# Graph attention with thresholded softmax: four equal row blocks, masks as the stationary operand

### What does this kernel compute?

```python
h = x @ W                                              # 8192 x 128
e = leaky_relu((h @ a_src)[:, None] + (h @ a_dst)[None, :], 0.2)
valid = (adj > 0) & (h.sum(axis=1) != 0)[None, :]
att = where(valid, softmax(where(valid, e, -1e9), axis=1), 0)
L = valid.sum(axis=1)
attention = where(att >= 1e-4, att, 0) * L[:, None]
attention = where((att.max(axis=1) > 1e-4)[:, None], attention, 0)
out = layernorm(x + elu(h + attention @ h))
```

### Which lines change?

Rows go in four blocks of 256, in 32 units of 2,048 mask bytes per partition. The mask codes are read as fp8e5 alone. In the main product the masks are the stationary operand and the high and low parts of both scaled copies of h the moving one, 256 columns each, so each 128-row tile accumulates in rows and needs no turning back. d, s and z are made as rows by matmuls with a 32-column stationary operand and turned by VectorE. The test s+d > 0 is made for 512 rows (two blocks) at once, in halves of four 128-node chunks, of which VectorE takes 6 and ScalarE 26. Five of the 16 product groups (three before) are ScalarE's; the low parts move from GpSimd to VectorE. x is loaded ahead of all adjacency. The row-wise end goes tile by tile. Every engine's order is written out.

```diff
...
-BLOCKS = (384, 384, 256)
+BLOCKS = (256, 256, 256, 256)
...
+UNIT = 2048
+CHU = tuple(UNIT // b for b in BLOCKS)
...
+H_ON_ACT = (1, 2, 3, 4, 5, 6, 7, 8, 9, 10, 11, 12, 13, 14, 15)
+PRODUCTS_ON_ACT = (2, 5, 7, 9, 12)
+
+H_FOUR = 6
+
+DVE_HALVES = (3, 4, 6, 8, 10, 13)
...
+            load_x(0)
+            sp.dma_start(W_sb[:], W).then_inc(w_loaded, 16)
+            for q in range(1, 8):
...
+            def rows_of_d(q):
+
+                pe.wait_ge(xT_loaded[q], 16)
+                wait(pe, d_out, q - 1)
+                piece = xT_all[:, q * XP:(q + 1) * XP].rearrange("p (c g i) -> p g c i", g=4, i=32)
+                for g in range(4):
+                    last = nc.tensor.matmul(d_rows[q % 2][g * 32:(g + 1) * 32, 0:PER * 32], wa_wide[:], piece[:, g],
+                                            start=True, stop=True, tile_position=(0, g * 32))
+                last.then_inc(d_made, 1)
+
...
+            def main(n, u, t):
...
+                for i, c in enumerate(chunks_of(k)):
+                    for side, masks in ((B_SIDE, masks_of(k)), (D_SIDE, by_chunk(T2[:, k % RT], k))):
+                        first = u == 0 and i == 0 and side == B_SIDE
+                        last = nc.tensor.matmul(acc_of(j)[:, side * 2 * F:(side + 1) * 2 * F],
+                                                masks[:, i, t * P:(t + 1) * P].bitcast(fp8e5), moving[:, c, side, :],
+                                                start=first, stop=(u == NU[n] - 1 and i == CHU[n] - 1),
+                                                skip_group_check=True)
...
+                for c in range(first, first + HALF):
+                    last = nc.scalar.activation(C_pair[pair][:, c, :].bitcast(fp8), s_rows[pair][:], ACT.Relu, scale=BIG,
+                                                bias=tab[:, c, COL_BIG:COL_BIG + 1], saturate=False)
+                last.then_inc(upper_act, 1)
...
+                    for side in (D_SIDE, B_SIDE):
+                        for c in range(QUAD):
+                            k = p * QUAD + c
+                            last = nc.scalar.activation(WBD[:, k, side, :], h4[:, c, :], ACT.Copy,
+                                                        scale=DB[:, side, k:k + 1])
+                else:
+                    last = nc.scalar.copy(h_home(p), h4)
+                last.then_inc(h_copied_act, 1)
...
+            def turn_d(q):
+                dve.wait_ge(d_made, q + 1)
+                vec.transpose(turned[:, q % 2].rearrange("p c i -> p (c i)"), d_rows[q % 2][:, 0:PER * 32]
+                              ).then_inc(d_out, 1)
+                dve.wait_ge(d_out, q + 1)
+                vec.tensor_copy(tab[:, q * PER:(q + 1) * PER, :], turned[:, q % 2, :, 0:NW]).then_inc(d_turned, 1)
...
+            def products(p):
+                wait_copies(dve, p + 1)
+                cols = slice(p * QUAD, (p + 1) * QUAD)
+                h4 = h_home(p).unsqueeze(2).to_broadcast([P, QUAD, 2, F])
+                factor = DB[:, :, cols].rearrange("p s c -> p c s").unsqueeze(3).to_broadcast([P, QUAD, 2, F])
+                vec.tensor_tensor(WBD[:, cols], h4, factor, ALU.mult).then_inc(products_made, 1)
+
+            def lows(p):
+                if p in PRODUCTS_ON_ACT:
+                    dve.wait_ge(h_copied_act, copies_before(p + 1, True))
+                else:
+                    dve.wait_ge(products_made, products_before(p + 1))
+                cols = slice(p * QUAD, (p + 1) * QUAD)
+                vec.tensor_tensor(halves[:, cols, :, :, LOW], WBD[:, cols], halves[:, cols, :, :, HIGH],
+                                  ALU.subtract).then_inc(low_dve, 1)
...
-                for T, branch in ((T1, UPPER), (T2, LOWER)):
-                    last = vec.scalar_tensor_tensor(words(used(T[:, m % RT, :], m)), words(masks_of(m)), branch * WORD,
-                                                    words(used(above[:, m % NA, :], m)), ALU.bitwise_and, ALU.bitwise_and)
-                last.then_inc(t_done, 1)
...
+            def cut_masks(k):
+                dve.wait_ge(above_ready, k + 1)
+                vec.tensor_tensor(words(masks_of(k)), words(masks_of(k)), words(by_chunk(above[:, k % NA], k)),
+                                  ALU.bitwise_and).then_inc(cut_both, 1)
+
+            def cut_lower_masks(k):
+
+                if k >= RT:
+                    dve.wait_ge(main_done, unit_done(k - RT))
+                dve.wait_ge(cut_both, k + 1)
+                vec.tensor_scalar(words(by_chunk(T2[:, k % RT], k)), words(masks_of(k)), LOWER * WORD, None,
+                                  ALU.bitwise_and).then_inc(cut_lower, 1)
...
+            def sum_acc(j):
+                n = max(b for b in range(NB) if FIRST[b] <= j * P)
+                dve.wait_ge(main_done, main_tiles(n, NU[n] - 1, j - tile_of(n, 0)))
+
+                wait(dve, y_made, j + 1 - RING)
+                vec.tensor_reduce(accS[:, j % RING], acc_of(j)[:].rearrange("p (s f h) -> p s f h", s=2, h=2), AX.X,
+                                  ALU.add).then_inc(acc_summed, 1)
+
+            def scale_upper(j):
+                dve.wait_ge(acc_summed, j + 1)
+
+                wait(dve, neg_made, j + 1 - RING)
+                vec.scalar_tensor_tensor(Y[:, j % RING], accS[:, j % RING, B_SIDE], FA[:, j:j + 1], h_own[:, j, :],
+                                         ALU.mult, ALU.add).then_inc(y_part, 1)
+
+            def scale_lower(j):
+                dve.wait_ge(y_part, j + 1)
+                vec.scalar_tensor_tensor(Y[:, j % RING], accS[:, j % RING, D_SIDE], FC[:, j:j + 1], Y[:, j % RING],
+                                         ALU.mult, ALU.add).then_inc(y_made, 1)
+
...
-            for g in range(NG):
-                wait_products(pool, g + 1)
-                cols = slice(g * CH, (g + 1) * CH)
-                for E, parts in ((WB, WB_parts), (WD, WD_parts)):
-                    last = gp.tensor_tensor(parts[:, cols, :, LOW], E[:, cols, :], parts[:, cols, :, HIGH],
-                                            ALU.subtract)
-                last.then_inc(low_made, 1)
...
```

VectorE's written-out order from the last piece of d to the first cut:

```diff
+            top_of_d()
+            valid_masks(0)
+            test_upper(13)
+            branch_masks(0)
+            arguments()
+            valid_masks(1)
+            valid_masks(2)
+            weights_of_sums()
+            branch_masks(1)
+            branch_masks(2)
+            valid_masks(3)
+            products(0)
+            branch_masks(3)
+            lows(0)
+            valid_masks(4)
+            valid_masks(5)
+            branch_masks(4)
+            branch_masks(5)
+            products(1)
+            products(3)
+            lows(1)
+            lows(2)
+            products(4)
+            valid_masks(6)
+            lows(3)
+            branch_masks(6)
+            lows(4)
+            products(6)
+            lows(5)
+            lows(6)
+            valid_masks(7)
+            valid_masks(8)
+            branch_masks(7)
+            branch_masks(8)
+            valid_masks(9)
+            products(8)
+            branch_masks(9)
+            lows(7)
+            row_factors(0)
+            lows(8)
+            row_thresholds(0)
+            for k in range(10, 13):
+                valid_masks(k)
+            for k in range(10, 13):
+                branch_masks(k)
+            cut_masks(0)
...
```

More of the change, by code:

```diff
@@ L27 @@
 MAXB, MAXT = max(BLOCKS), max(TILES)
+RING = max(2, MAXT)
 OWN = ROWS // P
-CH = 4
+CH = 8
 NG = N // (P * CH)
 NC = N // P
-STEPS = NB * NG
+PAIR = 512
+QUAD = 4
+NQ = NC // QUAD
+UNIT = 2048
+CHU = tuple(UNIT // b for b in BLOCKS)
+NU = tuple(NC // c for c in CHU)
+BASE = tuple(sum(NU[:n]) for n in range(NB))
+UNITS = sum(NU)
+HALF = 4
+NH = NC // HALF
 NADJ = 3
-NV = 3
+NV = 4
 NA = 3
@@ L165, in graph_attention @@
[L165 to L175, removed]
+        bn = sb("bn", [P, RING, 6], fp32)
@@ L262, in wait_products @@
[L262 to L273, removed]
-        def block(k):
[L276 to L280, removed]
@@ L282, in masks_of, with chunks_of @@
-        def masks_of(k):
[L283 to L293, removed]
+        def block(k):
+            n = max(b for b in range(NB) if BASE[b] <= k)
+            return n, k - BASE[n]
+        def chunks_of(k):
+            n, u = block(k)
+            return range(u * CHU[n], (u + 1) * CHU[n])
@@ new lines, in masks_of, with by_chunk, halves_before, half_of @@
+        def masks_of(k):
+            n, _ = block(k)
+            c, at = chunks_of(k), FIRST[n] % PAIR
+            return C_pair[FIRST[n] // PAIR][:, c[0]:c[-1] + 1, at:at + BLOCKS[n]]
+        def by_chunk(buffer, k):
+            return buffer.rearrange("p (c m) -> p c m", m=BLOCKS[block(k)[0]])
+        def halves_before(half, on_dve):
+            return sum((h in DVE_HALVES) == on_dve for h in range(half))
+        def half_of(k):
+            n, _ = block(k)
+            return FIRST[n] // PAIR * NH + -(-(chunks_of(k)[-1] + 1) // HALF)
```

(338 more changed lines are left out.)

926 lines of the change are left out of this document (407 added, 519 removed).

### What did one profiled run look like?

The page is one execution under the profiler, slowest core; times in us unless marked ns, Lnnn a source line. Parts: engine busy times, 40 slices in busy tenths (PEclk is TensorE's granted clock), DMA queues, the critical chain, the costliest instruction groups (busy, mean ns, idle before and its releaser), DMA issues.

```text
span 240.9 us, 4101 instructions; the slowest of 8 cores (235.4 to 240.9 us)
## 1 busy us (share of the span) xinstructions
PE 192.7 (80%) x1448; PEld 126.0 (52%) x1448; DVE 176.4 (73%) x408; ACT 173.0 (72%) x400; POOL 61.8 (26%) x58
## 2 busy tenths in 40 slices
PE   0697672974787469875699999998999999899980
PEld 0687652633654125542245455554555667688860
DVE  0133289999999899999999887389897531866424
ACT  2079909897660799997899198899995736799610
POOL 6000010599996004555300000002120100212101
PEclk9999887596575757999799999999999999999996
DMA  2999959866578878434478644624602000001000
GB/s 73 286 316 317 332 189 297 271 253 205 198 254 241 252 232 319 137 133 140 139 269 322 208 144 156 242 95 143 199 4 60 9 0 0 3 0 35 22 0 23
DMA packets 10804, 39.25 MB, mean 163 GB/s; under 512 B 1184, under 2 KB 3616, under 8 KB 10784
## 3 DMA queue, kind: packets, MB, share of 16 engines
q1 hardware_dynamic: 10784, 39.00, 49.1%
HBM read 38.47 MB, written 0.52 MB: 162 GB/s over the span
## 4 chain that ended last, share of the span: by engine, by line
PE 42%; DVE 24%; DMA 17%; issue 9%; ACT 4%; SPq 3%; DVEq 0%; POOLq 0%; POOL 0%
PE accA L430 19%; PE accC L430 18%; DMA adj<-adj 8%; DMA xT_all<-xT 8%; DVE V L606 6%; DVE T L723 4%; ACT above L510 3%; DVE C L625 3%; PE stat L388 3%; DVE WB L714 2%; DVE WD L715 2%; DVE C L636 2%; SPq L304 2%; DVE E L786 1%; SPq L301 1%
## 5 line engine op out<-in xcount | busy, mean ns | idle before, releaser
L510 ACT ACTIVATE above<-thr,dbig 128x384 fp8e4<-128x384 f32 (+1 forms) x192 | 88.3, 649 | 8.2 <-PE thr L411 5.3
L430 PE MATMUL accA<-T,WB 128*128 128x384 fp8e4 (+1 forms) x384 | 65.8, 316 | 4.4 <-DVE T L723 4.2
L430 PE MATMUL accC<-T,WD 128*128 128x384 fp8e4 (+1 forms) x384 | 65.0, 313 | 0.0
L430 PEld LDWEIGHTS accA<-T,WB 128*128 128x128 bf16 x384 | 35.9, 99 | 27.7 <-issue 10.7
L430 PEld LDWEIGHTS accC<-T,WD 128*128 128x128 bf16 x384 | 38.2, 100 | 19.3 <-issue 2.2
L606 DVE TENSOR_SCALAR V<-adj 128x1536 uint8<-128x1536 int32 (+1 forms) x48 | 46.2, 962 | 0.6 <-DMA adj<-adj 0.6
L723 DVE SCALAR_TENSOR_TENSOR T<-C,above 128x384 uint32<-128x384 uint32 x64 | 33.8, 570 | 10.0 <-ACT above L510 7.0
L871 POOL TENSOR_TENSOR WB<-WB 128x512 bf16<-128x512 f32 x16 | 24.8, 1549 | 35.8 <-DVE WD L715 26.1
L498 ACT ACTIVATE C<-accA,dbig 128x384 fp8e4<-128x384 f32 x64 | 30.8, 713 | 0.0
L636 DVE SCALAR_TENSOR_TENSOR C<-C,V 128x384 uint32<-128x384 uint32 x32 | 29.3, 916 | 0.0
L388 PE MATMUL stat<-C,WE 128*32 128x384 fp8e4 (+1 forms) x256 | 20.3, 425 | 8.8 <-DVE C L636 8.8
(11 more groups left out here) (118 smaller groups left out, 170.2 us busy)
## 6 DMA issues: line engine op xcount, KB each, us to landing
adj<-adj SPq DMA_DIRECT2D x32, 768.0 KB, 5.4
adj<-adj SPq DMA_DIRECT2D x16, 512.0 KB, 3.8
xT_all<-xT SPq DMA_DIRECT2D x8, 512.0 KB, 12.5
E<-x SPq DMA_DIRECT2D x2, 192.0 KB, 11.8
out<-E SPq DMA_DIRECT2D x2, 192.0 KB, 2.6
E<-x SPq DMA_DIRECT2D x1, 128.0 KB, 2.1
out<-E SPq DMA_DIRECT2D x1, 128.0 KB, 1.8
E<-WT SPq DMA_DIRECT2D x1, 64.0 KB, 1.9
```

The costliest lines, as they stand in the source:

```text
L430: last = nc.tensor.matmul(acc[:, 0:BLOCKS[n]], weights[:, g * CH + c, :, part], chunk(masks[:, m % RT, :], m, c).bitcast(fp8), start=(g == ...
L510: last = nc.scalar.activation(chunk(above[:, m % NA, :], m, c).bitcast(fp8), thr[n % 2][:, 0:BLOCKS[n]], ACT.Relu, scale=-BIG, bias=dbig[: ...
```

### How fast was the old version?

| | |
|---|---|
| Median of 3 timed runs (lowest, highest) | 242.51 us (242.03, 242.71) |
| Span of the profiled execution, slowest core (all cores) | 240.9 us (235.4 to 240.9) |
| Busy: TensorE, VectorE, ScalarE, GpSimd | 192.7, 176.4, 173.0, 61.8 us |
| HBM read | 38.47 MB |
| TensorE clock granted, core 0, from 60 to 80 us, from 140 to 160 us | 0.59, 1.00 |

### What did the forecast say?

The wait for block 0's threshold bounds the start, then nearly balanced TensorE, ScalarE and VectorE. First products at 75 us, 124 of work and 10 of losses give 209; with the tail 217 us, range 207 to 229.

### Faster or slower?

The edit saved 6.4% of the run time.

| | before | after |
|---|---|---|
| Median (lowest to highest) | 242.61 us (242.03 to 243.37) | 226.93 us (226.25 to 227.19) |
| Profiled execution: time, span of the slowest core | span 240.9 us | 227.19 us, span 225.3 us |
| Busy TensorE, VectorE, ScalarE, GpSimd | 192.7, 176.4, 173.0, 61.8 us | 170.5, 167.6, 178.4, 14.1 us |
| First cut of a mask, end of the last main matmul | 88.5, 233.1 us | 78.2, 218.9 us |

The changed kernel takes 0.9357 of the time of before (95% interval 0.9328 to 0.9387), 15.7 us less.

A forecast was written before the change was run, and what follows sets the result against it.

The forecast's parts named there:

- x alone ahead brings the maximum of d 8 to 9 us forward: Start: 4 MB of x loaded alone land near 21.5 us, so the maximum of d comes 8 to 9 us earlier.
- VectorE's list up to the threshold takes 45 us: Start: VectorE's work counted up to block 0's threshold gives 45 us, and ScalarE's the same.
- First products near 75 us, 13 earlier: End of the start: block 0's first products come near 75 us, 13 earlier than before.
- Its 8 MB of adjacency for block 0: Start: block 0 needs 8 MB of adjacency instead of 12.6.
- Moving the low parts to VectorE loses the contention: VectorE takes GpSimd's low parts, some 1.1 us for each of 16 groups; its mask step, stretched from 0.55 to 1.39, recovers.
- TensorE's columns cost as before: Main product: 262,144 columns as before, at 0.87 us for eight 256-column matmuls, make 111 us.
- The rival: Main product: unhidden mask loads or low clock make a matmul 0.17 us instead of 0.11, 257 us; slower: 0.04.
- From first product to last: 124 us of work and 10 of losses: Main stretch: TensorE's 111 us plus 10 for sums and 3 for transposes; some 8% lost to waits and low clock.
- ScalarE, counted at 122 us: After first products: 256 tests at 0.37 us make 94 us, plus nine halves at 2.4 and small things, 122.
- VectorE, counted at 110: After first products: VectorE has about 110 us of work.
- Tail of 8 us: End: a tail of 7 to 8 us per tile, lengthened a little by separate tiles and the store.
- its first reason: Start: block 0 cannot be cut or multiplied until its threshold is known; less adjacency and earlier d bring first products forward.

### Why was the prediction right in direction, and 10 us too low?

**Measured cause of the gain.** The change saved 15.7 us (242.6 to 226.9) because it made the wait for block 0's threshold shorter without paying for it with more and narrower operations. Of the 15.6 us between the two spans, 10.3 lie ahead of the first cut (88.5 to 78.2 us), 3.9 between it and the end of the last main matmul (144.6 to 140.7 us), and 1.4 behind that.

The shorter wait alone is no gain. With four 256-row blocks alone the old kernel made its first cut at 77.9 us, and took 253.7 us, 11 more: ScalarE's busy time went from 173.0 to 190.5 us and VectorE's from 176.4 to 187.7, and from the first cut to the last main matmul it took 165.7 us. In the changed kernel, with nearly the same first cut (78.2 us), these sums are 178.4 and 167.6 us, and the way is 140.7.

Three other parts were undone one at a time in the changed kernel. With the tests of s+d made for 256 columns instead of 512 for two blocks at once it took 7.3 us more, with the low parts on GpSimd 9.5, with adjacency loaded between the pieces of x 6.7. Their sum, 23.5 us, is close to the 26.8 us between the old kernel with four blocks and the changed one; that they add up is argued, not shown. The masks as stationary operand, the way d, s and z are made, the cheaper form of the cuts and the tile-wise end were not isolated; TensorE's busy time fell from 192.7 to 170.5 us, and what that brought stays open.

The changed kernel and its four variants follow one timetable from the third block's first lower cut (the second cut of a unit, which makes the mask of the lower branch): 49.2 us to the last lower cut and 16.9 to the end of the span. These are rows of three of them, for the instructions that write T (duration smallest, median and largest in ns; first and last start in us); the changed kernel first.

```profile
L857 DVE TENSOR_SCALAR T<-C x16: 418/424/456, 80.0 to 154.0; 128x512 uint32<-128x512 uint32 x16
L857 DVE TENSOR_SCALAR T<-xT_all x16: 408/426/429, 159.2 to 208.4; 128x512 uint32<-128x512 uint32 x16
```

With adjacency between the pieces of x:

```profile
L859 DVE TENSOR_SCALAR T<-C x16: 418/422/481, 86.6 to 162.6; 128x512 uint32<-128x512 uint32 x16
L859 DVE TENSOR_SCALAR T<-xT_all x16: 409/426/427, 167.6 to 216.8; 128x512 uint32<-128x512 uint32 x16
```

With the low parts on GpSimd:

```profile
L851 DVE TENSOR_SCALAR T<-C x16: 412/420/1076, 81.4 to 163.2; 128x512 uint32<-128x512 uint32 x16
L851 DVE TENSOR_SCALAR T<-xT_all x16: 407/426/429, 168.2 to 217.4; 128x512 uint32<-128x512 uint32 x16
```

With half the adjacency bytes it is 75.7, 152.6 and 201.8 us, with split tests 83.0, 166.3 and 215.5. Everything that these variants cost or save happens ahead of that cut. Behind it, in the changed kernel, TensorE is busy for 58.8 of the 59 us from 160 to 219 us; the cuts wait for ScalarE's tests (17.1 us in 11 waits) and twice for TensorE, and TensorE for nobody.

Step by step:

- *x alone ahead brings the maximum of d 8 to 9 us forward.* It came 7 us earlier, at 26.4 us. With adjacency between the pieces of x again, the maximum in the changed kernel came 7.1 us later and the kernel took 6.7 us more, nearly one for one. In the old kernel x ahead of the adjacency, with VectorE's early masks taken away, brought the maximum only 3.4 us forward, since 64 matmuls for s, d and z set the pace, and the kernel took 3 us more.
- *VectorE's list up to the threshold takes 45 us.* It took 70.4 - 25.7 = 44.7 us. This step held.
- *First products near 75 us, 13 earlier.* They came at 80.5 us, and the first cut 10.3 us earlier; here the sum missed by 5.5 us, of which 4.9 lie behind the threshold. The forecast counted work up to the threshold and one round of tests. (Its 8 MB of adjacency for block 0 are 8.4 MB in the unit of its 12.6.) It passed over the order behind it: masks of units 10, 11 and 12 stand ahead of the first cut, and two of these waited 2.4 us for their transfer. With half the bytes the threshold was known 1.7 us earlier and the first cut came 4.3 us earlier, and the kernel took 220.6 us.
- *Moving the low parts to VectorE loses the contention.* Right: with them on GpSimd VectorE's steps beside it took 1.7 to 2 times as long, and the kernel took 236.4 us. Part of that is no contention: TensorE once waited 4.0 us for GpSimd's result.
- *TensorE's columns cost as before.* Right at full clock: 109 ns for each 256 columns. The rival said that the weight loads show or that TensorE stays at the low clock, 0.17 us a matmul and 257 us in all. No weight load showed. The low clock did come, but did not stay: it averaged 0.73 from 80 to 85 us and 0.50 from 110 to 115 us, with matmuls 0.21 us apart at 81 us, and was 1.00 from 120 to 200 us. The rival's sum of 257 us also left out the 13 us of sums and transposes that the forecast's own sum has.
- *From first product to last: 124 us of work and 10 of losses.* It was 138.4 us, 4.4 more. From 80.5 to 160 us TensorE was busy for 70.3 of 79.5 us at a mean granted clock of 0.94, and behind that it lost nothing, so the losses are 9 us of idle time and the low clock. With half the bytes the way from the first unit's lower cut to the third block's took 76.9 instead of 79.2 us, 2.3 less. ScalarE, counted at 122 us, was busy for 111, and VectorE, counted at 110, for 99.
- *Tail of 8 us.* It was 6.4 us from the last matmul to the end of the span; and 1.9 us lie between span and device time, which the sum had left out. In the kernel before, the last main matmul ended at 233.1 us and not at about 232, so its tail was 7.8 us, a little under the 8 to 9 that the forecast started from.

Together 5.5 + 4.4 - 1.6 + 1.9 = 10.2 us, from 217 to the profiled run's 227.2. The measured time was inside the range of 207 to 229 us, near its upper end.

What the prediction did not price is its first reason taken by itself: a smaller block 0 alone is a loss of 11 us. Its sum came within 10 us because it also counted the wider tests and VectorE's steps without GpSimd beside them.

### What carries over to other kernels?

Smaller blocks shorten the time to the first result but multiply fixed costs: count the operations of every engine before cutting a block, and see whether steps that don't depend on the block (here the test s+d > 0) can be made for two blocks in one operation. An engine that looks idle is not free help if it slows the one that is full: ask of GpSimd's share what it adds to VectorE's durations beside it. In a written-out order look at what stands between a result and its first use; here three mask steps stood ahead of the first cut, and two of them waited 2.4 us for their transfers.

### What did the runs show of the hardware?

- VectorE beside a working GpSimd: the adjacency step (int32 to bytes, one SBUF input) went from 1.22 to 2.06 us, the joining step (two inputs) from 0.67 to 1.31, the products (two inputs) from 1.22 to 2.06. The Trainium skill, GPSIMD Engine Reference, section 8 (Key points), says that GpSimd shares its SBUF interfaces with VectorE and contends with its two-port modes and with instructions with two SBUF inputs. The joining step and the products, with two inputs each, agree, at factors of 2.0 and 1.7. The adjacency step, with one input, agrees only if it ran in a two-port mode, which no run here shows.
- ScalarE's test costs 0.37 us for 256 columns and 0.58 for 512, so 0.82 ns a column and 0.16 us fixed. The Trainium skill, ScalarE: Activation LUTs, section "What ACT_TABLE_LOAD costs", gives 0.833 ns an element and, with a pointer as bias, 280 ns less 93 ns of overlap; the slope agrees, the fixed part is somewhat smaller here, and the measurement decides.
- Supply can hold up the work though its queue is idle for stretches: in the changed kernel transfers ran at about 300 GB/s on many stretches and all but stood still from 84 to 96 us. After its adjacency step at 75.2 us VectorE's order came back to the three buffers only at 92.9 us; from 98.8 us on it waited 2.2 us for the next transfer.
